# DLRM tower on one core: small-table lookups in two float32r pieces, gathered rows transposed as fp32

**Profile.** The page is one execution under the profiler, slowest core; times in us unless marked ns, Lnnn a source line. Parts: engine busy times, 40 slices in busy tenths (PEclk is TensorE's granted clock), DMA queues, the critical chain, the costliest instruction groups (busy, mean ns, idle before and its releaser), DMA issues.

```text
span 144.9 us, 3870 instructions
## 1 busy us (share of the span) xinstructions
PE 107.3 (74%) x1626; PEld 73.6 (51%) x1626; DVE 94.3 (65%) x234; ACT 66.2 (46%) x112; POOL 94.8 (65%) x102
## 2 busy tenths in 40 slices
PE   6506998595999999939556999416995659348993
PEld 2102343232445444428455989406985449237982
DVE  0254478578799999764999878957123849475401
ACT  3104082555779585483737485303350606309131
POOL 5377778777787777777777777777777777720000
PEclk9985799999999999986977999995599999855799
DMA  4998444444455994322222212222222111210000
GB/s 72 243 231 220 165 164 167 155 163 159 167 129 172 246 243 165 104 54 59 58 55 51 55 50 59 59 54 54 54 59 54 51 51 54 54 41 0 5 0 1
DMA packets 5891, 14.49 MB, mean 100 GB/s; under 512 B 2553, under 2 KB 2681, under 8 KB 5618
## 3 DMA queue, kind: packets, MB, share of 16 engines
q1 hardware_dynamic: 2658, 7.69, 17.8%
q0 software_dynamic: 3072, 6.30, 17.0%
q10 hardware_dynamic: 144, 0.26, 1.1%
HBM read 14.24 MB, written 0.00 MB: 98 GB/s over the span
## 4 chain that ended last, share of the span: by engine, by line
POOL 63%; issue 20%; PE 8%; DMA 5%; POOLq 1%; DVE 1%; ACT 1%
POOL rows_in L207 63%; DMA id_and_base<-gather_ids 3%; PE dots L317 3%; PE h2y_ps L332 3%; DMA rows_in<-table,row_of 2%; POOLq L62 1%; PE h2y_ps L342 1%; PE turned_ps L332 1%; PE h_ps L332 1%; PE turned_ps L252 1%; ACT et_flat L214 1%; PE dots L302 0%; DVE h L505 0%; DVE y_sb L510 0%; DVE row_of L472 0%
## 5 line engine op out<-in xcount | busy, mean ns | idle before, releaser
L207 POOL DMA_INDIRECT rows_in<-table,row_of x96 | 92.8, 966 | 32.3 <-issue 29.0
L252 PE MATMUL turned_ps<-ident,rows_in 128*128 128x128 bf16 x192 | 16.9, 240 | 19.8 <-DMA rows_in<-table,row_of 14.8
L278 PE MATMUL dots<-onehot,byte 125*128 125x512 bf16 x128 | 29.5, 384 | 0.0
L214 DVE COPY et_flat<-turned_ps 128x768 uint16<-128x768 uint16 x16 | 15.7, 984 | 16.2 <-PE turned_ps L252 16.0
L271 PE MATMUL dots<-onehot,tab 125*128 125x512 bf16 x64 | 16.9, 412 | 10.4 <-DMA tab<-table 10.4
L252 PEld LDWEIGHTS turned_ps<-ident,rows_in 128*128 128x128 bf16 x192 | 12.9, 107 | 22.4 <-DMA rows_in<-table,row_of 15.8
L214 ACT COPY et_flat<-turned_ps 128x768 uint16<-128x768 uint16 x16 | 13.6, 850 | 22.6 <-PE turned_ps L252 22.5
L233 DVE COPY z<-packed 32x64 f32<-32x64 f32 (+1 forms) x90 | 21.3, 236 | 2.8
L489 DVE TENSOR_SCALAR onehot<-small_half,row_num 128x512 bf16<-128x512 f16 x64 | 20.0, 383 | 4.1 <-ACT small_half L415 4.1
L233 ACT COPY z<-packed 32x64 f32<-32x64 f32 (+1 forms) x54 | 15.3, 284 | 13.4 <-DVE packed L522 7.4
L403 ACT CAST et_flat<-dots 128x512 uint16<-128x512 f32 x8 | 20.0, 2502 | 2.6 <-PE dots L278 2.6
(11 more groups left out here) (30 smaller groups left out, 54.3 us busy)
## 6 DMA issues: line engine op xcount, KB each, us to landing
tab<-table SPq DMA_DIRECT2D x8, 500.0 KB
small_bc<-small_ids SPq DMA_DIRECT2D x1, 1536.0 KB, 19.8
rows_in<-table,row_of POOLq DMA_INDIRECT x96, 3.4
w_sb<-w SPq DMA_DIRECT2D x1, 1024.0 KB, 9.1
w_sb<-w SPq DMA_DIRECT2D x1, 512.0 KB, 9.2
small_bc<-small_ids ACTq DMA_DIRECT2D x1, 256.0 KB, 5.3
small_bc<-small_ids SPq DMA_DIRECT2D x1, 256.0 KB, 11.1
dense_at<-dense SPq DMA_DIRECT2D x16, 2.0 KB
```

What stands on the lines that cost most here:

```text
L207: nc.gpsimd.indirect_dma_start(out=rows_in[:, g % RING, c, :], out_offset=None, in_=table, in_offset=bass.IndirectOffsetOnAxis(ap=row_of[: ...
L214: return copy(et_halves[:, g * GROUP:(g + 1) * GROUP, 0:2 * N_GATHER].rearrange("p s (f h) -> p s f h", h=2), turned[:, g % 2].rearrange(" ...
L252: mm = nc.tensor.transpose(turned[:, g % 2, h, c * P:(c + 1) * P], rows_half[:, g % RING, c, h], ident[:])
L278: mm = nc.tensor.matmul(picked[:, i % 2, 1, :], byte[0:n, i % 2, r * P:(r + 1) * P], onehot[0:n, i % 2, r, :], start=(r == 0 and byte is b ...
```

**Old kernel.**

| | before |
|---|---|
| median of 2 runs | 145.65 us |
| the profiled execution's own time | 146.73 us |
| its span in the trace | 144.9 us |
| mean granted TensorE clock, share of full | 0.894 |
| PE busy (matmul) | 107.3 us, 74% |
| DVE busy | 94.3 us, 65% |
| ACT busy | 66.2 us, 46% |
| POOL busy | 94.8 us, 65% |
| first product of two embeddings starts at | 64.11 us |

**Reference program.**

```python
e = stack([tbl_f[ids[:, f]] for f in range(32)], axis=1)   # 512 x 32 x 128
dot = einsum('bnd,bmd->bnm', e, e)
z = dot[:, iu, ju]                                         # pairs above the diagonal: 496
h = concatenate([z, dense_ctx], axis=1)                    # 512 x 512
h = maximum(h @ W_top1 + b_top1, 0)                        # 512 x 512
h = maximum(h @ W_top2 + b_top2, 0)                        # 512 x 256
y = h @ W_top3                                             # 512 x 1
```

**Patch.** The table is split on the chip into two float32r pieces: ACT copies it to `top`, and DVE writes `tab - top` to `low`. Both are multiplied with a float32r one-hot matrix, in 16 matmuls per table that accumulate in one PSUM bank, and ACT alone writes the sum to `et` as fp32. There are four such banks in turn in place of two pairs. The one-hot matrix is compared from the int32 ids directly; the copy of the ids to fp16 is gone. The gathered rows are transposed as fp32, three transposes per group in place of six, and copied as fp32 words in place of pairs of 16-bit halves. The identity is fp32.

```diff
-        onehot = sb("onehot", [P, 2, RPP, S], BF16)
+        top = sb("top", [P, 2, RPP, P], F32R)
+        low = sb("low", [P, 2, RPP, P], F32R)
+        onehot = sb("onehot", [P, 2, RPP, S], F32R)
...
         def place_group(copy, g):
-            return copy(
-                et_halves[:, g * GROUP:(g + 1) * GROUP, 0:2 * N_GATHER].rearrange(
-                    "p s (f h) -> p s f h", h=2),
-                turned[:, g % 2].rearrange("p h (s f) -> p s f h", s=GROUP).bitcast(U16))
+            return copy(et[:, g * GROUP:(g + 1) * GROUP, 0:N_GATHER],
+                        turned[:, g % 2].rearrange("p (s f) -> p s f", s=GROUP))
...  (TensorE)
                 for c in range(CHUNKS):
-                    for h in range(2):
-                        mm = nc.tensor.transpose(turned[:, g % 2, h, c * P:(c + 1) * P],
-                                                 rows_half[:, g % RING, c, h], ident[:])
+                    mm = nc.tensor.transpose(turned[:, g % 2, c * P:(c + 1) * P],
+                                             rows_in[:, g % RING, c, :], ident[:])
...
-                if i >= 2:
-                    pe.wait_ge(top_placed, i - 1)
-                    pe.wait_ge(low_placed, i - 1)
+                if i >= PICKS:
+                    pe.wait_ge(small_placed, i - PICKS + 1)
                 for r in range(RPP):
                     pe.wait_ge(onehot_made, i * RPP + r + 1)
-                    nc.tensor.matmul(picked[:, i % 2, 0, :], tab_top[0:n, i % T_SLOTS, r],
-                                     onehot[0:n, i % 2, r, :],
-                                     start=(r == 0), stop=(r == RPP - 1))
-                pe.wait_ge(bytes_dve, i + 1)
-                pe.wait_ge(bytes_act, i + 1)
+                    pe.wait_ge(top_made, i + 1)
+                    nc.tensor.matmul(picked[:, i % PICKS, :], top[0:n, i % 2, r],
+                                     onehot[0:n, i % 2, r, :], start=(r == 0), stop=False)
+                pe.wait_ge(low_made, i + 1)
                 for r in range(RPP):
-                    for byte in (byte1, byte0):
-                        mm = nc.tensor.matmul(picked[:, i % 2, 1, :],
-                                              byte[0:n, i % 2, r * P:(r + 1) * P],
-                                              onehot[0:n, i % 2, r, :], ...)
+                    mm = nc.tensor.matmul(picked[:, i % PICKS, :], low[0:n, i % 2, r],
+                                          onehot[0:n, i % 2, r, :], start=False, stop=(r == RPP - 1))
...  (ACT)
-                nc.scalar.copy(et_low[:, :, N_GATHER + i, 0], picked[:, i % 2, 1, :]
-                               ).then_inc(low_placed, 1)
+                nc.scalar.copy(et[:, :, N_GATHER + i], picked[:, i % PICKS, :]
+                               ).then_inc(small_placed, 1)
...
-                nc.scalar.copy(small_half[:, i % 2, :], small_bc[:, i, :]).then_inc(small_halved, 1)
...
-                nc.scalar.mul(byte1[...], tab_byte[0:small_parts[i], i % T_SLOTS, :, 1], 256.0
-                              ).then_inc(bytes_act, 1)
+                    act.wait_ge(low_made, i - 1)
+                nc.scalar.copy(top[0:n, i % 2], tab[0:n, i % T_SLOTS]).then_inc(top_made, 1)
...  (DVE)
-            def place_small(i):
-                dve.wait_ge(small_picked, i + 1)
-                nc.vector.tensor_copy(et_top[:, :, N_GATHER + i, 1], picked[:, i % 2, 0, :]
-                                      ).then_inc(top_placed, 1)
...
                 for r in range(RPP):
-                    nc.vector.tensor_scalar(onehot[:, i % 2, r, :], small_half[:, i % 2, :],
+                    nc.vector.tensor_scalar(onehot[:, i % 2, r, :], small_bc[:, i, :],
                                             row_num[:, r:r + 1], None, ALU.is_equal
                                             ).then_inc(onehot_made, 1)
-                nc.vector.tensor_copy(byte0[...], tab_byte[0:small_parts[i], i % T_SLOTS, :, 0]
-                                      ).then_inc(bytes_dve, 1)
+                dve.wait_ge(top_made, i + 1)
+                nc.vector.tensor_tensor(low[0:n, i % 2], tab[0:n, i % T_SLOTS], top[0:n, i % 2],
+                                        ALU.subtract).then_inc(low_made, 1)
```

More of the change, by code:

```diff
@@ L32 @@
 T_SLOTS = 3
+PICKS = 4
 D_SLOTS = 4
@@ L38 @@
 F32 = mybir.dt.float32
+F32R = mybir.dt.float32r
 F16 = mybir.dt.float16
@@ L42 @@
 U16 = mybir.dt.uint16
-U8 = mybir.dt.uint8
 def small_features(rows):
@@ L70, in sem @@
             return ctx.enter_context(nc.semaphore(name))
-        ident = sb("ident", [P, P], BF16)
+        ident = sb("ident", [P, P])
         id_and_base = sb("id_and_base", [P, 2, N_GROUPS * CHUNKS], I32)
@@ L76, in build @@
         rows_in = sb("rows_in", [P, RING, CHUNKS, P])
-        rows_half = rows_in[:].rearrange("p g c d -> p (g c d)").bitcast(BF16).rearrange(
-            "p (g c d h) -> p g c h d", g=RING, c=CHUNKS, h=2)
         small_bc = sb("small_bc", [P, N_SMALL, S], I32)
-        small_half = sb("small_half", [P, 2, S], F16)
         row_num = sb("row_num", [P, RPP])
@@ L83, in build @@
         tab = sb("tab", [P, T_SLOTS, RPP, P])
[L84 to L89, removed]
-        onehot = sb("onehot", [P, 2, RPP, S], BF16)
+        top = sb("top", [P, 2, RPP, P], F32R)
+        low = sb("low", [P, 2, RPP, P], F32R)
+        onehot = sb("onehot", [P, 2, RPP, S], F32R)
         et_flat = sb("et_flat", [P, S * F])
         et = et_flat[:].rearrange("p (s f) -> p s f", f=F)
-        et_top = et_flat[:].bitcast(BF16).rearrange("p (s f h) -> p s f h", f=F, h=2)
-        et_halves = et_flat[:].bitcast(U16).rearrange("p (s w) -> p s w", w=2 * F)
-        et_low = et_flat[:].bitcast(U16).rearrange("p (s f h) -> p s f h", f=F, h=2)
         mask_low = sb("mask_low", [P, HALF], I32)
@@ L111, in build @@
         turned_ps = psum("turned_ps", [P, 2, 512])
-        turned = turned_ps[:].rearrange("p b w -> p (b w)").bitcast(BF16).rearrange(
-            "p (b h n) -> p b h n", b=2, h=2)[:, :, :, 0:GROUP * N_GATHER]
+        turned = turned_ps[:, :, 0:GROUP * N_GATHER]
         dots = psum("dots", [P, D_SLOTS, QUADS, F])
@@ L117, in build @@
         last_h1 = dots[:].rearrange("p m c f -> p m (c f)")
-        picked = dots[:].rearrange("p (b h) c f -> p b h (c f)", b=2)
+        picked = dots[:].rearrange("p b c f -> p b (c f)")
         ids_loaded = sem("ids_loaded")
@@ L131, in build @@
         gathered = [sem(f"gathered{i}") for i in range(RING)]
-        small_halved = sem("small_halved")
         onehot_made = sem("onehot_made")
         small_picked = sem("small_picked")
-        top_placed = sem("top_placed")
-        low_placed = sem("low_placed")
+        small_placed = sem("small_placed")
         transposed = sem("transposed")
@@ L140, in build @@
         products_done = sem("products_done")
-        bytes_dve = sem("bytes_dve")
-        bytes_act = sem("bytes_act")
+        top_made = sem("top_made")
+        low_made = sem("low_made")
         shifted = sem("shifted")
@@ L270, in _ @@
                     pe.wait_ge(onehot_made, i * RPP + r + 1)
-                    nc.tensor.matmul(picked[:, i % 2, 0, :], tab_top[0:n, i % T_SLOTS, r],
-                                     onehot[0:n, i % 2, r, :],
-                                     start=(r == 0), stop=(r == RPP - 1))
-                pe.wait_ge(bytes_dve, i + 1)
-                pe.wait_ge(bytes_act, i + 1)
-                for r in range(RPP):
-                    for byte in (byte1, byte0):
-                        mm = nc.tensor.matmul(picked[:, i % 2, 1, :],
-                                              byte[0:n, i % 2, r * P:(r + 1) * P],
-                                              onehot[0:n, i % 2, r, :],
-                                              start=(r == 0 and byte is byte1),
-                                              stop=(r == RPP - 1 and byte is byte0))
+                    pe.wait_ge(top_made, i + 1)
+                    nc.tensor.matmul(picked[:, i % PICKS, :], top[0:n, i % 2, r],
+                                     onehot[0:n, i % 2, r, :], start=(r == 0), stop=False)
+                pe.wait_ge(low_made, i + 1)
+                for r in range(RPP):
+                    mm = nc.tensor.matmul(picked[:, i % PICKS, :], low[0:n, i % 2, r],
+                                          onehot[0:n, i % 2, r, :], start=False, stop=(r == RPP - 1))
                 mm.then_inc(small_picked, 1)
@@ L289, in group_products @@
                 if g == 0:
-                    pe.wait_ge(top_placed, N_SMALL)
-                    pe.wait_ge(low_placed, N_SMALL)
+                    pe.wait_ge(small_placed, N_SMALL)
                 elif k >= D_SLOTS and g % GPB == 0:
@@ L418, in _ @@
                     act.wait_ge(small_picked, i - 1)
-                nc.scalar.mul(byte1[0:small_parts[i], i % 2, :], tab_byte[0:small_parts[i], i % T_SLOTS, :, 1], 256.0
-                              ).then_inc(bytes_act, 1)
+                    act.wait_ge(low_made, i - 1)
```

(23 more changed lines are left out.)

**After the run.** Run time went up by 5.7%.

The changed kernel takes 153.97 us (two runs, 153.19 and 154.76), against 145.65 us: 1.057 times the time before, 95% interval 1.032 to 1.082. It is slower by over 2%, and outside the predicted range. The ratios here and in the experiments compare executions in the faster of the two states that a kernel's executions fall into, while a time given for a kernel is the median of all its runs. The profiled execution took 154.76 us and spans 153.0 us, 8.1 us more than before.

What follows compares the result with a forecast made beforehand. GpSimd's issue of the 96 gathers was taken to set the end. Last transposes 0.12 us more and their copy 0.3 less made 0.2 us less: 145.65 - 0.2 = 145.4 us, range 144.4 to 147.0.

Steps and rivals of the forecast that it cites:

- What bounds the kernel: Whole kernel: GpSimd's 96 gather issues of 966 ns with about 0.30 us between them, some 121.5 us, set the end.
- The change leaves the 96 issues alone: GpSimd's gathers: issues stay as they were, the last issued at about 126.6 us; time freed in lookups becomes waiting for rows.
- The prediction's sum of the path: End of the kernel: only the last group's transposes and copy change, 0.2 us less in all.
- three fp32 transposes: Last group, on TensorE: three at 315 ns each are 0.95 us, 0.12 us more than before.
- the copy of the gathered rows: Last group, after the transposes: half as many elements moved, estimated at 0.5 us, 0.3 us less.
- A shift of some tenths up or down: Gather issues in the first half: DVE's wider fp32 operations may hold some up, shifting the time by some tenths.
- should get shorter: Lookup stage, over near 64 us: shorter through 16 matmuls per table for 24, one result write for two, no id copy.
- The slack that was predicted: TensorE has caught up long before the end, idle 14.8 us ahead of transposes, waiting for gathered rows.
- The rival: TensorE lookups: 128 float32r matmuls at 1.26 us, 161 us, stop the gathers; about 220 us; slower by over 2% given 0.09.

**Why the prediction was wrong.**

The main cause: the changed DVE instructions (the compares that make the one-hots, and the subtractions that make `low`) hold up GpSimd's gather issues, which set the end of the kernel. A gather issue grew from 966 to 1046 ns on average, 96 x 80 ns = 7.7 us, and that is nearly all of the 8.1 us by which the span grew. With the ids and the upper piece given to DVE from PSUM the kernel took 145.25 us, 0.999 times the kernel before (0.995 to 1.004). The float32r matmuls, the fp32 transposes and the sizes were those of the change; two result banks in place of four, and the subtraction in two halves, came with the edit.

What bounds the kernel: right. The prediction put the end down to the 96 issues and the pauses between them. That chain is still there (POOL 62%, pauses 19%), the pauses still 0.30 us.

"The change leaves the 96 issues alone": this step failed. The number of issues stayed, their length did not. The prediction's sum of the path then held only the last transposes and copy, and gave the right small figures for the wrong thing: three fp32 transposes were set at 0.95 us and took 0.92; the copy of the gathered rows was set at 0.5 us and took 0.49.

"A shift of some tenths up or down may come from how often DVE's wider fp32 operations hold up an issue in the first half": this is the term of the sum that was mis-sized. The mechanism was named, its size was not taken from any row, and it measured 7.5 us in the start of the last issue. The kernel before had the rows to size it with, issues of 1.24 and 1.30 us in place of 0.94 over byte copies of DVE (start us, us, engine line op, tiles, shapes, count; idle before in brackets):

```profile
17.69 1.24 POOL L207 DMA_INDIRECT rows_in<-table,row_of  x1 [0.31 <-issue]
18.12 0.69 DVE L493 CAST byte<-tab 125x1024 bf16<-125x1024 uint8 x1 [1.87 <-DMA tab<-table]
...
34.12 0.69 DVE L493 CAST byte<-tab 125x1024 bf16<-125x1024 uint8 x1 [0.71 <-DMA tab<-table]
34.32 1.30 POOL L207 DMA_INDIRECT rows_in<-table,row_of  x1 [0.30 <-issue]
```

The first of these issues ends 0.12 us behind the byte copy (18.93 against 18.81 us), the second 0.81 us behind it (35.62 against 34.81). With such rows, eight new subtractions of 1.2 us and 64 compares, all in 4-byte types and from SBUF, could have been priced at up to a DVE instruction's length for each issue that meets one, instead of at some tenths in all.

Which instructions hold an issue, the runs took apart. With the ids compared from PSUM alone the kernel took 147.44 us, and issues in the midst of the compares ran 0.94 us, though each compare grew from 483 to 742 ns. (The ids were then fp32 in place of int32; the place and the type were not taken apart.) With only the subtraction's upper piece from PSUM it took 151.34 us; the subtractions held nothing, and one issue of 3.21 us was held by a whole train of eight compares. The start of the last issue tells it without the landing: 134.39 us as changed, 131.46 without the holding subtractions, 126.71 without the holding compares, 125.27 without both, 126.87 in the kernel before, whose byte copies hold issues too. The parts do not add up: taking off the compares alone gains 7.7 us, the subtractions alone 2.9, both 9.1. An explanation that fits, but that no run took apart, is that a held issue shifts all later ones and so decides which of them meet a DVE instruction.

The Trainium skill's page "SBUF — State Buffer" (section "Who interferes with whom") says that GpSimd and DVE share a pair of SBUF ports, and that a copy, cast or tensor_scalar between SBUF operands in a 2-port mode, or a tensor_tensor with both inputs in SBUF against a GpSimd instruction that reads SBUF, blocks GpSimd if it starts first. For the changed instructions the traces fit both: issues of 1.19 to 1.28 us under the compares and 1.62 us under the subtraction, and 0.94 us under either once an operand came from PSUM; which mode an instruction ran in, no trace shows. In its section "A bandwidth-pool intuition that's wrong (but worth ruling out)" the same page of the Trainium skill puts the end of such a wait at about 115 ns behind DVE's end. The issue of 3.21 us agrees: it ended at 54.55 us, 0.12 us behind the compares' end at 54.43. Under the subtraction that figure does not hold: there the issue ended 0.81 us behind DVE's end.

That the lookup stage "should get shorter": hardly. The first product of embeddings starts at 63.43 us in place of 64.11, although TensorE has 16 matmuls per table in place of 24 and the result is written once in place of twice. ACT waits 39.5 us for table loads, ahead of the copies that make the upper piece; its byte copies in the kernel before had waited 22.7 us for them. That the loads set the length of the stage is likely, but no run took it apart. The slack that was predicted there is real: with ids and upper piece from PSUM the first product starts at 67.80 us and the kernel is no slower. Little of it was then left: in that trace a ring slot was freed at 88.52 us, 0.24 us ahead of the issue that fills it.

The rival, float32r matmuls at the fp32 price of four times 315 ns, 1.26 us for 512 columns: it did not come. The two groups of float32r matmuls took 469 and 421 ns on average, against 412 and 384 ns for the bf16 ones, and runs of eight took as little as 2.06 and 1.98 us in all.

What stays open: the last gather's rows landed 3.62 us after its issue began, in place of 2.51, worth 1.1 us of the 8.1. It does not need the changed matmuls and transposes: with nothing of the change but an added subtraction it was 3.43 us, and with those in place and both operands from PSUM 2.48. With only the ids from PSUM it was 3.03, with only the upper piece from PSUM 3.52, so in these single traces it is longest where issues were held most. What sets it was not tried. Nor was it tried why the one-hots compared from fp16 ids into bf16, also SBUF to SBUF, hold hardly any issue in the kernel before (0.94 to 1.03 us in their midst), nor what let one train of compares hold an issue to its end when others let issues through.

**What to carry to other kernels.**

Where GpSimd's DMA issues set the end, ask of every new DVE instruction beside them where its operands lie, before asking how long it runs: here a compare of 742 ns with its fp32 ids in PSUM lengthened no issue, and one of 483 ns with int32 ids in SBUF lengthened issues by 0.24 us and more. An engine's count of instructions on the chain is not its time; look in the trace for the longest instruction of the bounding kind and what ran beside it, and price the change by that. Slack in a stage covers a longer stage, not the hold-ups that it causes on the engine that has none.

**What the runs showed of the hardware that had not been expected.**

The two kinds of DVE instruction hold an issue in different ways. Under an fp32 subtraction with both operands in SBUF, the issue ended 0.81 us behind DVE's end (19.33 + 1.62 = 20.95, DVE's end 20.14), most of an issue's own 0.94 us. Only an issue that starts while the subtraction runs is held so. With the ids in PSUM and the subtraction as changed, each of the eight issues that started under a subtraction ended 0.81 to 0.84 us behind it, while an issue at 35.20 us, 0.13 us ahead of a subtraction at 35.33, took 0.94 us. Under a train of compares (eight in a row) an issue ended 0.12 us behind the train's end, once 3.21 us after its start, while most issues got through before the train was over, 0.24 to 0.34 us late. The byte copies of the kernel before show both: the issue that started under one ended 0.81 us behind it, the one that had started ahead of it 0.12 us behind.
